# A wait on the vector engine's own semaphore between the two weighting products of each gathered tile

## The chip, the core and the metric

The kernel runs on one core of one Trainium2 chip. The metric is the device time of one execution in microseconds (us). The core has five engines that run side by side: TensorE (PE; its weight loads are listed as PEld), VectorE (DVE), ScalarE (ACT), GpSimd (POOL) and SyncE (SP, which only issues transfers). They are ordered by semaphores alone: an instruction may raise a semaphore when it ends, and an engine may wait until a semaphore has reached a value.

## What is computed

An image batch of shape (4, 128, 32, 32) goes through four layers in a row: a windowed attention block (L0), two deformable convolutions with a residual (L1), full attention over the 1024 pixels (L2), and attention along rows and columns (L3). The change lies in the second deformable convolution of L1, which has 3x3 = 9 taps and 64 input channels. Its sampling, cut to what matters:

```python
sy = oy + base_y            # learned offsets per pixel and tap
sx = ox + base_x
val = (gather(y0, x0) * wy0*wx0 + gather(y0, x0+1) * wy0*wx1
       + gather(y0+1, x0) * wy1*wx0 + gather(y0+1, x0+1) * wy1*wx1) * mask
out = einsum('ncphw,ocp->nohw', val, w)
```

So for each pixel and tap four neighbouring cells of 64 channels are fetched, each is multiplied by its own weight, and the four are added.

## The kernel before

The four images are four batches that share one core. For each engine a function `batch(b)` lists the work of one image as steps, and a hand-written order (`ORDERS`, a digit string per engine) says which batch takes the next step on this engine. So the order on each engine is fixed, and an engine that waits in one step holds back the steps of other batches behind it.

Each image has 1024 pixels, worked on as 8 tiles of 128 pixels (one pixel per partition). For the second deformable convolution SP writes the image four times, each copy shifted by one cell, into a table in HBM (`table2a` for even batches, `table2b` for odd ones), so that one row holds a patch of four neighbouring cells (256 numbers). POOL then fetches patches: for each tile it issues 9 indirect transfers (L574), one per tap, into `g2t`, a buffer of two slots that tiles take in turn. Before the gathers of tile t it waits (`slot_free`) until DVE has finished with tile t-2. The 72 gathers of one image are called a gather run below. The first, one-tap convolution has 8 such gathers per image (L562).

DVE works on a tile when its 9 gathers have landed (`gathered2`). It multiplies the 36 gathered vectors by their weights `w42`, in place, in two products of 18 vectors each (L1045); waits on its own semaphore `dve_own` (L1048); adds the halves of each patch into `half` (L1049), which raises `slot_free`; and adds again into `val` (L1054). PE transposes `val` (L1445), ACT copies the transposes out (L727), and after every second tile PE does the convolution proper (L1457), ACT the batch norm (L737) and DVE the activation and the residual (L1063 to L1068). When all 8 tiles are through, L2 of the same image follows (normalization, scores L1512, maxima L1096, transposes L1530, products L1538), then L3. Meanwhile the other batches' steps stand between these on every engine. PE also runs dummy matmuls between its steps (`fill`, L1228).

The two products write different halves of the tile and read nothing of one another. No wait stands between them.

Of the kernel before, what the change touches and what calls it, by code (L numbers as in the profile page):

```python
# [13 lines left out]
ALU = mybir.AluOpType  # L14
# [4 lines left out]
P = 128  # L19
# [14 lines left out]
CH = C // 2  # L34
TAPS = 9
# [74 lines left out]
class Counts:  # L110
# [5 lines left out]
    def at(self, sem, b, n=None):  # L116

        per = self.per[sem.name]
        return b * per + (per if n is None else n)
# [21 lines left out]
def build(nc, x, weights, vectors, rows, base1, base2, masks, identb_in, y):  # L141
    ctx = ExitStack()
    with ctx:
# [3 lines left out]
        def sem(name):  # L147
            return ctx.enter_context(nc.semaphore(name))
# [130 lines left out]
        def quarter(q):  # L279
            return slice(q * 2 * P, (q + 1) * 2 * P)  # L280
# [20 lines left out]
        dve_own = sem("dve_own")  # L301
# [520 lines left out]
        def _(dve):  # L822
            v = nc.vector
            own = Steps()
# [121 lines left out]
            def batch(b):  # L946
# [92 lines left out]
                for t in range(TILES):  # L1039
                    s = t % SLOTS  # L1040
                    dve.wait_ge(gathered2[s], at(gathered2[s], b, 16 * TAPS * (t // SLOTS + 1)))
                    gv = g2t[:, s, :, :].rearrange("p t (k c) -> p (t k) c", c=CH)
                    wv = w42[:, s2, t, :, :].rearrange("p t k -> p (t k)").unsqueeze(2)
                    for part in (slice(0, 2 * TAPS), slice(2 * TAPS, 4 * TAPS)):
                        last = v.tensor_tensor(gv[:, part, :], gv[:, part, :],  # L1045
                                               wv[:, part, :].to_broadcast([P, 2 * TAPS, CH]), ALU.mult)
                    last.then_inc(dve_own, 1)
                    dve.wait_ge(dve_own, own())  # L1048
                    v.tensor_tensor(half[:, :, :], g2t[:, s, :, 0:2 * CH], g2t[:, s, :, 2 * CH:],  # L1049
                                    ALU.add).then_inc(slot_free, 1)  # L1050
                    dve.wait_ge(slot_free, at(slot_free, b, t + 1))
                    if t >= 2 or b:
                        dve.wait_ge(t5_ready, at(t5_ready, b, t // 2))
                    v.tensor_tensor(val[:, t % 2, :].rearrange("p (t c) -> p t c", c=CH),  # L1054
                                    half[:, :, 0:CH], half[:, :, CH:], ALU.add).then_inc(val_ready, 1)
                    yield
                    if t % 2:
                        q = t // 2
                        xs = quarter(q)
                        dve.wait_ge(bn_ready, at(bn_ready, b, q + 1))  # L1060
                        if b >= 2 and q == 0:
                            dve.wait_ge(x4_ready, at(x4_ready, b - 2))
                        v.scalar_tensor_tensor(x3[:, s2, xs], bn[:, :], SLOPE, bn[:, :], ALU.mult,  # L1063
                                               ALU.max).then_inc(dve_own, 1)
                        dve.wait_ge(dve_own, own())
                        v.tensor_tensor(x3[:, s2, xs], x3[:, s2, xs], x2[:, s2, xs], ALU.add).then_inc(x3_ready, 1)
                        dve.wait_ge(x3_ready, at(x3_ready, b, q + 1))
                        v.bn_stats(st6[:, s2, q, :], x3[:, s2, xs]).then_inc(dve_own, 1)  # L1068
                        dve.wait_ge(dve_own, own())
                        yield  # L1070
# [70 lines left out]
                for a in range(2):  # L1141
                    for k in range(2):
                        last = v.tensor_tensor(lw[:, k, 1 - a, :, :],
                                               stat[:, k, a, :].unsqueeze(1).to_broadcast([P, TILES, TILES]),
                                               block_.unsqueeze(2).to_broadcast([P, TILES, TILES]), ALU.mult)
# [33 lines left out]
                for n in range(3, 4):  # L1179
                    last = v.tensor_copy(bd[W * n:W * (n + 1), :, W * n:W * (n + 1)],  # L1180
                                         ps[W * n:W * (n + 1), YB + 2, :].rearrange("p (u x) -> p u x", x=W))
# [8 lines left out]
                for hi in range(2):  # L1190
# [4 lines left out]
                    yield  # L1195

            batches = [batch(b) for b in range(B)]
            for _ in range(4):
                next(batches[0])
# [558 lines left out]
```

## Time and profile before

| what | us |
|---|---|
| median of three runs | 730.99 (726.35 to 734.36) |
| the profiled execution, its own time | 725.37 |
| span of the profiled execution, first to last instruction | 723.6 |
| PE busy | 601.8 (83%) |
| DVE busy | 430.7 (60%) |
| POOL busy | 345.4 (48%) |
| ACT busy | 305.9 (42%) |

The span is what the trace covers; 1.8 us of the profiled execution lie around it. Busy times are sums over stages with different limits, so that none of them says what sets the time. The chain that ended last is the view for this: it follows each instruction back to what released it. The timeline shows starts and durations, rounded to 0.01 us. In it, `x2` joins two instructions of one line that follow each other without idle time, and "issue" marks idle time in which the profile shows nothing waited for.

### The profile page before, as it was taken

The numbers are of one execution on the slowest core, as the hardware profiler recorded it, in microseconds if no ns is written. First come the engines' busy times: TensorE is split into PE (matmuls) and PEld (weight loads), VectorE is DVE, ScalarE is ACT, GpSimd is POOL, SyncE is SP. The second block draws the span as 40 slices with busy tenths as digits, with TensorE's granted clock in tenths as the row PEclk, the third lists the DMA queues.
The fourth block names the chain that finished last, engine by engine and source line by source line (L and its number), as shares of the span: only waits on it lengthen the run. The fifth ranks groups of instructions, "written<-read, shape, count | busy, mean of one in ns | idle before, by whom it ended". The sixth has DMA issues, their size and how long they took to land. (4 is left out here: it accounts for less than half of the span.)

```text
span 723.6 us, 10669 instructions
## 1 busy us (share of the span) xinstructions
PE 601.8 (83%) x4223; PEld 410.7 (57%) x4223; DVE 430.7 (60%) x895; ACT 305.9 (42%) x541; POOL 345.4 (48%) x370
## 2 busy tenths in 40 slices
PE   8796678894985998999989999889678988659974
PEld 4574345652644576665656677656445655436753
DVE  4534445646788666777876568686746656742313
ACT  2522463221452653426464555265244435115551
POOL 9200041777774277776041777772247777500000
PEclk9757777897898999999998999999799999979996
DMA  4000231333352233343223333333423333200000
GB/s 145 2 1 30 58 90 39 104 105 124 102 157 86 68 105 104 96 126 100 58 61 102 102 101 94 98 102 91 120 60 97 101 103 98 76 30 0 1 2 29
DMA packets 52121, 57.34 MB, mean 79 GB/s; under 512 B 39810, under 2 KB 40680, under 8 KB 51944
## 3 DMA queue, kind: packets, MB, share of 16 engines
q0 software_dynamic: 16224, 42.13, 19.8%
q1 hardware_dynamic: 35848, 14.55, 7.1%
q8 instruction: 33, 0.54, 0.3%
q14 instruction: 16, 0.13, 0.1%
HBM read 45.96 MB, written 10.69 MB: 78 GB/s over the span
## 5 line engine op out<-in xcount | busy, mean ns | idle before, releaser
L574 POOL DMA_INDIRECT g2t<-table2a,idx x144 | 145.4, 1010 | 87.6 <-issue 63.9
L574 POOL DMA_INDIRECT g2t<-table2b,idx x144 | 146.1, 1014 | 83.3 <-issue 83.3
L1045 DVE TENSOR_TENSOR g2t<-g2t,w 128x1152 f32<-128x1152 f32 x64 | 84.0, 1353 | 34.5 <-DMA g2t<-table2b,idx 17.9
L1228 PE MATMUL ps<-identb 128*128 128x512 bf16 x373 | 98.4, 396 | 6.7 <-DMA identb<-in_identb 2.6
L562 POOL DMA_INDIRECT g1t<-table,idx x32 | 32.8, 1024 | 110.7 <-DMA table<-y 101.9
L1538 PE MATMUL ps<-va,paT 128*128 128x128 f32 x512 | 64.6, 279 | 6.9 <-ACT paT L771 6.9
L1538 PEld LDWEIGHTS ps<-va,paT 128*128 128x128 f32 x512 | 60.1, 192 | 14.7 <-ACT paT L771 10.1
L1512 PE MATMUL ps<-ka,qa 128*128 128x512 f32 x128 | 62.3, 611 | 0.5 <-DVE x L1102 0.5
L1096 DVE TENSOR_REDUCE nmx<-ps 128x1 f32<-128x1024 f32 x32 | 39.0, 1218 | 39.6 <-PE ps L1512 39.5
L1228 PEld LDWEIGHTS ps<-identb 128*128 128x128 bf16 x373 | 35.9, 101 | 46.1 <-issue 7.1
L771 ACT COPY paT<-ps 128x512 f32<-128x512 f32 x64 | 36.7, 587 | 53.2 <-PE ps L1530 52.8
L1445 PE MATMUL ps<-wt,val 128*128 128x128 f32 x128 | 21.9, 298 | 31.7 <-DVE val L1054 31.3
L1457 PE MATMUL ps<-valT,wt 128*128 128x256 f32 (+1 forms) x160 | 44.9, 421 | 2.7 <-ACT valT L732 2.7
L727 ACT COPY valT<-ps 128x512 f32<-128x512 f32 x32 | 18.7, 584 | 63.2 <-PE ps L1445 63.0
L1530 PE MATMUL ps<-wt,pa 128*128 128x128 f32 x256 | 37.8, 275 | 7.7 <-ACT pa L763 3.6
L1049 DVE TENSOR_TENSOR half<-g2t 128x1152 f32<-128x1152 f32 x32 | 43.5, 1358 | 1.1
L763 ACT ACTIVATE pa<-ps,nmx 128x1024 f32<-128x1024 f32 x32 | 35.8, 1119 | 17.1 <-DVE nmx L1096 17.1
L1530 PEld LDWEIGHTS ps<-wt,pa 128*128 128x128 f32 x256 | 29.8, 140 | 21.6 <-issue 14.6
L1445 PEld LDWEIGHTS ps<-wt,val 128*128 128x128 f32 x128 | 15.9, 150 | 39.3 <-issue 19.7
L1457 PEld LDWEIGHTS ps<-valT,wt 128*128 128x128 f32 (+1 forms) x160 | 30.3, 206 | 14.0 <-issue 5.6
L1307 PE MATMUL ps<-k,q 64*128 64x128 f32 x256 | 33.0, 329 | 4.0 <-ACT vb L449 2.4
L1307 PEld LDWEIGHTS ps<-k,q 64*128 64x128 f32 x256 | 30.1, 229 | 9.5 <-issue 8.7
(231 smaller groups left out, 1042.9 us busy)
## 6 DMA issues: line engine op xcount, KB each, us to landing
table<-y SPq DMA_DIRECT2D x16, 256.0 KB, 4.0
g2t<-table2a,idx POOLq DMA_INDIRECT x144
g2t<-table2b,idx POOLq DMA_INDIRECT x144
x<-in_x SPq DMA_DIRECT2D x4, 512.0 KB, 3.8
table2a<-y SPq DMA_DIRECT2D x8, 256.0 KB, 3.7
table2b<-y SPq DMA_DIRECT2D x8, 256.0 KB, 3.7
out<-yo SPq DMA_DIRECT2D x4, 512.0 KB, 3.1
wt<-in_weights SPq DMA_DIRECT2D x1, 1218.5 KB, 6.1
```

The lines of the kernel that those rows point to most:

```text
L574: g.indirect_dma_start(out=g2t[:, t % SLOTS, tap, :], out_offset=None, in_=table2[b % 2], in_offset=bass.IndirectOffsetOnAxis(ap=idx2[:, b ...
L771: sc.copy(paT[:, m % 2, 4 * hf:4 * hf + 4, :], ps[:, apT_bank(b, hf), :].rearrange("p (t k) -> p t k", k=P)).then_inc(a_pT_sb, 1)
L1045: last = v.tensor_tensor(gv[:, part, :], gv[:, part, :], wv[:, part, :].to_broadcast([P, 2 * TAPS, CH]), ALU.mult)
L1049: v.tensor_tensor(half[:, :, :], g2t[:, s, :, 0:2 * CH], g2t[:, s, :, 2 * CH:], ALU.add).then_inc(slot_free, 1)
L1096: v.tensor_reduce(nmx[:, s:s + 1], banks(as_bank(b, m), 2), AX_X, ALU.max, negate=True).then_inc(a_max, 1)
L1228: mm(ps[:, bank, :].rearrange("p (n k) -> p n k", k=P), identb[:, :], identb[:, :].unsqueeze(1).to_broadcast([P, BANK // P, P]), start=Tru ...
L1307: last = mm(ps[:, s_bank(b, g) + jj, P * w:P * (w + 1)], q2[r, GW * g + w, :, :].rearrange("p e s -> p (e s)"), k2[r, GW * g + w, :, :].re ...
L1445: last = tr(ps[:, GB, P * k:P * (k + 1)], val[:, t % 2, P * k:P * (k + 1)], ident)
L1457: last = mm(ps[:, GB, 0:2 * P], wcol("conv2", k * C, (k + 1) * C)[0:r, :], valT[0:r, k, :], start=(k == 0), stop=(k == TPAIRS - 1))
L1512: last = mm(ps[:, as_bank(b, m) + hf, :], qa[:, P * m:P * (m + 1)], ka[:, half_of(hf)], start=True, stop=True)
L1530: last = tr(ps[:, apT_bank(b, hf), P * t:P * (t + 1)], pa[:, m % 2, px], ident)
L1538: last = mm(ao_at(b, m), paT[:, m % 2, t, :], va[:, t, :], start=(t == 0), stop=(t == TILES - 1))
```

## The change

The first product now raises `dve_own` too, and DVE waits for it before it starts the second. The wait between the second product and the addition stays. That is one more signal and one more wait for each of the 32 tiles of the four images.

```diff
                     for part in (slice(0, 2 * TAPS), slice(2 * TAPS, 4 * TAPS)):
-                        last = v.tensor_tensor(gv[:, part, :], gv[:, part, :],
-                                               wv[:, part, :].to_broadcast([P, 2 * TAPS, CH]), ALU.mult)
-                    last.then_inc(dve_own, 1)
-                    dve.wait_ge(dve_own, own())
+                        v.tensor_tensor(gv[:, part, :], gv[:, part, :],
+                                        wv[:, part, :].to_broadcast([P, 2 * TAPS, CH]), ALU.mult).then_inc(dve_own, 1)
+                        dve.wait_ge(dve_own, own())
                     v.tensor_tensor(half[:, :, :], g2t[:, s, :, 0:2 * CH], g2t[:, s, :, 2 * CH:],
                                     ALU.add).then_inc(slot_free, 1)
```

## Rows read from the trace of the kernel before

**Rows 1.** The page, part 4: shares of the chain that ended last, by line.

```profile
POOL g2t L574 17%; PE ps L1538 3%; PE ps L1512 2%; PE ps L1457 1%; PE ps L1598 1%; PE ps L1530 1%; PE ps L1483 1%; DVE g2t L1045 1%; DVE g1t L1017 1%; DMA table2b<-y 1%; DMA table2a<-y 1%; PE ps L1585 1%; DMA g1t<-table,idx 0%; PE ps L1649 0%; PE ps L1381 0%
```

**Rows 2.** The chain in order of time: start us, us, what.

```profile
394.25 0.94 POOL g2t L574
...
463.53 1.09 POOL g2t L574
...
467.70 2.64 DVE g2t L1045 x2
...
532.60 0.94 POOL g2t L574
...
629.73 2.64 DVE g2t L1045 x2
```

**Rows 3.** The four gather runs: stretch, its us, POOL's busy time in L574 (count).

```profile
123.53:217.28 93.75, 72.11 (x72) 0.87 0.41 117
247.61:341.59 93.98, 72.34 (x72) 0.98 0.35 106
394.25:489.15 94.90, 73.26 (x72) 0.97 0.33 99
532.60:627.93 95.33, 73.70 (x72) 0.98 0.33 98
sum 377.96, POOL 291.42; mean POOL 72.85
```

**Rows 4.** Line L574: ns min/median/max; then POOL's idle time before it, us, times.

```profile
L574 POOL DMA_INDIRECT g2t<-table2a,idx x144: 940/946/2067, 123.5 to 488.2; - x144
...
  issue: 147.2, 287
```

**Rows 5.** POOL's timeline, 443 to 449 us: start us, us, engine, line [idle before].

```profile
443.95 2.07 POOL L574 DMA_INDIRECT g2t<-table2a,idx  x1 [0.30 <-issue]
446.32 0.96 POOL L574 DMA_INDIRECT g2t<-table2a,idx  x1 [0.31 <-issue]
447.59 1.09 POOL L574 DMA_INDIRECT g2t<-table2a,idx  x1 [0.30 <-issue]
```

**Rows 6.** DVE's timeline in the same stretch.

```profile
443.85 2.62 DVE L1045 TENSOR_TENSOR g2t<-g2t,w 128x1152 f32<-128x1152 f32 x2
446.50 1.36 DVE L1049 TENSOR_TENSOR half<-g2t 128x1152 f32<-128x1152 f32 x1
447.89 0.76 DVE L1054 TENSOR_TENSOR val<-half 128x576 f32<-128x576 f32 x1
```

**Rows 7.** The same, from 445.21 us on: the second product alone.

```profile
445.12 1.35 DVE L1045 TENSOR_TENSOR g2t<-g2t,w 128x1152 f32<-128x1152 f32 x1
```

**Rows 8.** Line L1045: ns min/median/max; then DVE's idle time before it, us, times.

```profile
L1045 DVE TENSOR_TENSOR g2t<-g2t,w x64: 1347/1351/1360, 136.3 to 631.0; 128x1152 f32<-128x1152 f32 x64
...
  DMA g2t<-table2b,idx: 17.9, 9
  DMA g2t<-table2a,idx: 16.2, 7
```

**Rows 9.** POOL's timeline at the end of the first gather run.

```profile
217.58 0.95 POOL L562 DMA_INDIRECT g1t<-table,idx  x1 [0.30 <-issue]
...
220.08 1.15 POOL L562 DMA_INDIRECT g1t<-table,idx  x1 [0.30 <-issue]
```

**Rows 10.** Timeline, 459 to 467 us: tile 4 leaves its slot, tile 6 enters it.

```profile
462.44 1.36 DVE L1049 TENSOR_TENSOR half<-g2t 128x1152 f32<-128x1152 f32 x1
...
466.17 0.95 POOL L574 DMA_INDIRECT g2t<-table2a,idx  x1 [0.30 <-issue]
```

**Rows 11.** Line L1445: PE's idle time before it, us, times.

```profile
  DVE val L1054: 48.3, 17
```

**Rows 12.** Two stretches: us, PE busy (count), granted clock share, DMA share, GB/s.

```profile
277.10:280.50 3.40, 3.40 (x8) 0.50 0.41 113
281.00:288.00 7.00, 7.00 (x72) 1.00 0.38 109
```

## The prediction

> **What bounds the kernel now.** I read the page's chain of work that ended last, first its shares by line, then its pieces in order of time, because busy shares average over stages with different limits. By line, the gathers of the second deformable convolution (L574, on POOL) lead it with 17%; the next line has 3% [rows 1]. In order of time, the chain runs along POOL from 394.25 to the gather at 463.53, hands over to the product pair at 467.70, comes back to POOL at 532.60 and stays there until the last pair at 629.73 [rows 2]. The pieces shown reach back to 363.5 us only, so of the first two gather runs the chain itself says nothing.
>
> Next, the stretches of the four runs. Each holds 72 gathers, and its length is their busy time plus 71 gaps of 0.305 us: 72.11 + 71 x 0.305 = 93.8 for the first, which lasts 93.75 [rows 3]. The gap is the row's 0.30 "issue" [rows 5]. So within a run POOL never waits for a free slot: it sets the pace, and DVE follows. DVE's side says the same: 16 of the 32 product pairs find DVE idle, waiting for gathered data, 34.1 us in all [rows 8].
>
> The last view is the timeline of both engines around one tile, since what the change does to POOL is decided there. A gather takes 0.946 us in the median but up to 2.07 [rows 4]. The one at 443.95 takes 2.07 while the pair begins at 443.85 [rows 5, 6]. The first product ends at 443.85 + 1.35 = 445.20, the second runs from 445.12 to 446.47 [rows 7, 8]. The gather ends at 446.02, inside the second product. Held for 2.07 - 0.946 = 1.12 us up to 445.20, it must have come to need something DVE was holding at 445.20 - 1.12 = 444.08, that is 0.13 us after its start. It was let through when the first product ended, though the second had already begun. The next two gathers fit the same reading. The one at 446.32 needs it at 446.45, the second product ends at 446.47, and it takes 0.96, hardly held. The one at 447.59 needs it at 447.72, the addition ends at 446.50 + 1.36 = 447.86, and it takes 1.09, held 0.14 [rows 5, 6]. I found this triple in every pair that overlaps gathers: 7 in each run, and in the first run an eighth, whose pair holds a gather of the next image (1.15 us at 220.08) [rows 9].
>
> **The change, part by part.** Nothing is removed or moved. Each of 32 pairs gets one signal and one wait.
>
> The signal on the first product: both products have the same durations now, 1.347 to 1.360 us, and only the second raises a semaphore [rows 8]. I cost it at nothing.
>
> The wait on DVE: without one, the second product starts before the first has ended; the pair takes 2.62 us where two times 1.351 would be 2.70, an overlap of 0.08 [rows 6, 8]. With a wait, as between second product and addition today, the next starts 446.50 - (443.85 + 2.62) = 0.03 after the end [rows 6]. The wait so costs 0.08 + 0.03 = 0.11 us per pair, 32 x 0.11 = 3.5 us of DVE's time. Bounds: the same boundary in the same place gives the upper end; the lower is zero.
>
> Here a rule of the Trainium skill speaks against the row. "VectorE: DVE Perf Modes", section "The DRAIN you can't avoid", tells of eight copies that took the same time with a semaphore after each as with one after the last, so that a semaphore costs nothing extra. By it the sum is zero and the time stays at 725.4 on the profiled execution's own scale; the row's overlap of 0.08 and gap of 0.03 differ from it, and I go by the row.
>
> What stands behind the waiting instruction: on DVE the second product, the addition that frees the slot, the addition into `val`, and whatever the hand-written order puts next, such as another batch's maxima. PE waits for `val` in 17 places, 48.3 us in all [rows 11].
>
> The wait and POOL: the hold of the first product is unchanged, for that product keeps its start and its end. The second product now ends 0.11 later, at 446.58 in the example. The gather that needs DVE to let go at 446.45 is then held 0.13 instead of 0.02 and takes about 1.08 instead of 0.96. All behind it moves by 0.11: the addition, the third gather and its 0.14. So POOL, which has no slack inside a run, loses the same 0.11 per overlapped pair as DVE. The slots give no further wait: tile 4 leaves its slot at 462.44 + 1.36 = 463.80, and the gathers of tile 6 start at 466.17, 2.4 us later [rows 10].
>
> The sum along the path. Third run: the chain leaves POOL at the sixth pair (467.70), so 5 pairs slow POOL and 1 lies on the path itself, 6. Fourth run: 7 and the last, 8 [rows 2]. First run: the next image's first-convolution gathers follow at once (0.30 at 217.58), so 8 pairs slow POOL [rows 9]. Second run: 7 and its last pair, 8; I take this by the likeness to the fourth, as the chain does not reach it. That is 30 pairs of 32: 30 x 0.11 = 3.3 us. With the chain shown alone it would be 14 x 0.11 = 1.5, with none hidden 3.5.
>
> On the profiled execution's own time this gives 725.37 + 3.3 = 728.7. That execution lies under all three timed runs (726.35 to 734.36, median 730.99). The mean of these four is 729.3, and 729.3 + 3.3 = 732.6. I forecast 733.0, about 0.4% above it.
>
> **The rivals.**
>
> *Hidden.* DVE's 0.11 lies in the time it waits for data, and POOL's holds do not grow with it. For it: half the pairs begin by waiting for a landing [rows 8]. Against it: a held gather ends its hold just when a DVE instruction ends, three times in a row in the example. Left are the pairs on the path itself, two in the chain shown [rows 2] and up to four: 0.2 to 0.4 us, 725.7 on its own scale, some 729.7 as a run. The skill's free semaphore would end here too.
>
> *Faster.* The pause between the products lets POOL in, as it could not where one product begins before the other ends. The Trainium skill's "GPSIMD Engine Reference", section "Key points", says that GpSimd shares its SBUF interfaces with VectorE and contends with instructions that have two SBUF inputs; so does the row's 2.07 us gather. In numbers: all gathers of L574 take 291.42 us, 288 undisturbed ones 288 x 0.946 = 272.4, so holds are worth 19.0 us [rows 3, 4]. If all vanished, 725.4 - 19.0 + 0.4 = 706.8. It decides, past 1% (7.3 us), once 7.3 + 3.3 = 10.6 of the 19.0 vanish. Against it: the gather at 443.95 is let through between two products that overlap, so the door it would open is open already.
>
> *Slower by far.* `val` comes 0.11 later, PE waits longer before L1445, and the clock granted to it falls where it would have stayed. The trace shows a stretch with 0.50 of full speed and one with 1.00 beside it, 3.4 us at the lower level with PE busy throughout; a lapse like it costs half, 1.7 us, if PE is the bound there [rows 12]. It takes 7.3 - 3.3 = 4.0 us more, so three such lapses on the path (5.1): 725.4 + 3.3 + 5.1 = 733.8, some 738 as a run. Against it: in a gather run POOL is the bound, so PE has room to lose, and 0.11 is little beside waits of 48.3 / 17 = 2.8 us.
>
> **How the numbers follow.** The forecast has 0.66, hidden 0.17, faster 0.06, slower by far 0.11. What remains open inside the forecast is how each pair's first hold falls: it lies anywhere between 0 and 1.12 us, depending on where the gather stands when the pair begins, and new phases draw it afresh. As an estimate, 28 draws with a spread of 0.33 each move the sum by 1.7 either way. The runs themselves spread by 4 to 5 us about their mean. From 729.7 (hidden) less some 3 to 738 (slower) plus 2: 727 to 740. Both signs stay within 1% in most cases, about what a measurement of this kernel can tell from no change. Faster by over 1%: 0.07 (the rival, and a little for the spread). Slower by over 1%: 0.13 (the rival, and the upper end of the forecast). Within 1%: 0.80.
>
> **What would show it.** L1045 no longer joined: the second product starts 0.03 after the first's end instead of 0.08 before. In an overlapped pair the gather behind the held one takes 1.08 instead of 0.96; POOL's busy time in L574 rises from 291.4 to some 294.5, each run by 0.8, less or more by the first holds. Wrong: 0.96 unchanged there (hidden); the longest gathers gone and L574 under 281 (faster); L574 as forecast and yet over 7 us lost, with PE's granted clock lower in the stretches where it was full (slower by far); no change in the products' starts (the signal is free).

## The result, and the profile after

The changed kernel takes 728.65 us in the median of 20 runs, the kernel before 725.00 in 20 runs beside it. The ratio is 1.0057, with a 95% interval of 1.0032 to 1.0081: 4.1 us slower (2.3 to 5.9), within 1%. The ratio takes only runs within 1.5% of their kernel's fastest, which leaves out two of the kernel before (730.99 and 734.36). The profiled executions stand the same way, 729.16 against 725.37, with spans of 727.3 and 723.6: 3.7 us more.

The four gather runs of the changed kernel (columns as in [rows 3]):

```profile
121.77:217.06 95.29, 73.66 (x72) 0.89 0.39 115
248.32:343.06 94.74, 73.11 (x72) 0.98 0.35 105
395.40:491.03 95.63, 73.99 (x72) 0.97 0.33 98
534.29:630.29 96.00, 74.36 (x72) 0.98 0.33 98
sum 381.66, POOL 295.12; mean POOL 73.78
```

Their sum went from 377.96 to 381.66, by 3.70, and POOL's busy time in L574 from 291.42 to 295.12, by 3.70 as well. So between these two executions the gather runs hold the whole loss, and in them the gathers themselves do; the gaps between gathers did not change. What lies outside the runs cancels out: 1.8 less before the first run, where TensorE's granted clock was 0.80 of full speed against 0.78, 1.4 more after the last, where it was 0.83 against 0.87, and smaller pieces between.

One tile in the timeline of the changed kernel, DVE first, then POOL, as in [rows 5] and [rows 6]. L1045 is still the products; the addition is now L1048, and the one into `val` L1053:

```profile
445.36 2.74 DVE L1045 TENSOR_TENSOR g2t<-g2t,w 128x1152 f32<-128x1152 f32 x2
448.13 1.36 DVE L1048 TENSOR_TENSOR half<-g2t 128x1152 f32<-128x1152 f32 x1
449.52 0.76 DVE L1053 TENSOR_TENSOR val<-half 128x576 f32<-128x576 f32 x1
```

```profile
445.59 1.93 POOL L574 DMA_INDIRECT g2t<-table2a,idx  x1 [0.30 <-issue]
447.82 1.09 POOL L574 DMA_INDIRECT g2t<-table2a,idx  x1 [0.31 <-issue]
449.22 1.09 POOL L574 DMA_INDIRECT g2t<-table2a,idx  x1 [0.30 <-issue]
```

The pair takes 2.74 instead of 2.62, that is 0.12 more. The first gather is held to the first product's end, as before. The second one starts at 447.82, needs DVE to let go 0.13 later, at 447.95, and the second product now lasts to 448.10: it takes 1.09 where it took 0.96. The third takes 1.09 as before. So the pair 0.96, 1.09 of [rows 5] has become 1.09, 1.09.

The chain in order of time, where [rows 2] had the two products joined:

```profile
469.34 1.37 DVE g2t L1045
470.73 1.37 DVE g2t L1045
...
632.06 1.37 DVE g2t L1045
633.45 1.37 DVE g2t L1045
```

It takes the same way as before: along POOL in the third run up to the sixth pair, again along POOL in the whole fourth run up to the last pair.

### The profile page after: what moved, and what is told of

It is laid out like the page before. It is cut to its first block and busy times, and to the rows that moved or that the text cites. A ratio compares the mean times of both kernels' runs of the same rounds, so it can differ in the third digit from the quotient of the medians.

```text
span 727.3 us, 10669 instructions
## 1 busy us (share of the span) xinstructions
PE 602.5 (83%) x4223; PEld 412.5 (57%) x4223; DVE 430.1 (59%) x895; ACT 306.0 (42%) x541; POOL 349.3 (48%) x370
## 5 line engine op out<-in xcount | busy, mean ns | idle before, releaser
L574 POOL DMA_INDIRECT g2t<-table2a,idx x144 | 147.7, 1025 | 87.6 <-issue 63.9
L574 POOL DMA_INDIRECT g2t<-table2b,idx x144 | 147.5, 1024 | 84.1 <-issue 84.1
L1045 DVE TENSOR_TENSOR g2t<-g2t,w 128x1152 f32<-128x1152 f32 x64 | 86.9, 1357 | 37.2 <-DMA g2t<-table2b,idx 18.1
L562 POOL DMA_INDIRECT g1t<-table,idx x32 | 32.8, 1024 | 108.4 <-DMA table<-y 99.6
L1456 PE MATMUL ps<-valT,wt 128*128 128x256 f32 (+1 forms) x160 | 46.5, 434 | 2.7 <-ACT valT L732 2.7
L1048 DVE TENSOR_TENSOR half<-g2t 128x1152 f32<-128x1152 f32 x32 | 43.4, 1358 | 1.1
```

What stands on the lines that cost most here:

```text
L574: g.indirect_dma_start(out=g2t[:, t % SLOTS, tap, :], out_offset=None, in_=table2[b % 2], in_offset=bass.IndirectOffsetOnAxis(ap=idx2[:, b ...
L1045: v.tensor_tensor(gv[:, part, :], gv[:, part, :], wv[:, part, :].to_broadcast([P, 2 * TAPS, CH]), ALU.mult).then_inc(dve_own, 1)
L1456: last = mm(ps[:, GB, 0:2 * P], wcol("conv2", k * C, (k + 1) * C)[0:r, :], valT[0:r, k, :], start=(k == 0), stop=(k == TPAIRS - 1))
```

## The experiments

Each was timed beside the kernel before, on the same chip. For each profile I also took the hold of a pair's first, second and third gather, that is the gather's duration less the undisturbed 0.946 us. The first is the one under way when the pair's first product ends, the other two follow it. The numbers are means over the 29 pairs that have gathers beside them (28 of them beside gathers of L574, one beside L562):

| kernel | first, ns | second | third | L574 busy, us | time against before (95%) |
|---|---|---|---|---|---|
| before | 493 | 18 | 141 | 291.4 | |
| after | 501 | 142 | 141 | 295.1 | 1.0057 (1.0032 to 1.0081) |
| longer pause | 500 | 268 | 142 | 298.4 | 1.0090 (1.0054 to 1.0126) |
| one product | 1599 | none | 143 | 322.0 | 1.0485 (1.0434 to 1.0536) |
| split addition | 542 | 18 | 8 | 289.6 | 0.9954 (0.9928 to 0.9980) |
| pieces | 351 | 17 | 9 | 284.3 | 0.9904 (0.9866 to 0.9941) |
| `val` late by 0.13 | 549 | 18 | 143 | 293.4 | 1.0026 (0.9996 to 1.0055) |
| `val` late by 0.37 | 529 | 18 | 141 | 293.6 | 1.0063 (1.0018 to 1.0108) |

With one product there is no second product to hold a gather, so the next one meets the addition and stands under "third". In the two last rows a third gather that had waited for its slot is left out.

**A longer pause.** The changed kernel, with a tiny operation and its wait put into the pause:

```diff
                     for part in (slice(0, 2 * TAPS), slice(2 * TAPS, 4 * TAPS)):
+                        if part.start:
+                            v.memset(tick[:, :], 0.0).then_inc(dve_own, 1)
+                            dve.wait_ge(dve_own, own())
                         v.tensor_tensor(gv[:, part, :], gv[:, part, :],
```

> From the kernel after: the same tiny operation with its wait between the two products, so that the pause is 0.18 longer still and the pair takes 0.30 more than in the kernel before. Theory: the gather that waits for the second product's end is held 0.30 longer than before, in 29 pairs: POOL's time in L574 rises by 28 x 0.30 = 8.4 to about 300, and the kernel loses 30 x 0.30 = 9 us against before, 1.2%. Rival (a pause between the products lets gathers through, the longer the better): L574 under the 295.2 of the kernel after, and a time under its 0.6% over before. Rival (the loss was one of the clock or of chance): no growth with the pause, 0 to 4 us.

DVE's timeline of one tile (L1049 are the products here, L1052 the addition), and POOL's beside it:

```profile
440.09 1.36 DVE L1049 TENSOR_TENSOR g2t<-g2t,w 128x1152 f32<-128x1152 f32 x1
441.52 0.06 DVE L1047 MEMSET tick<- 128x1 f32 x1
441.61 1.36 DVE L1049 TENSOR_TENSOR g2t<-g2t,w 128x1152 f32<-128x1152 f32 x1
443.01 1.36 DVE L1052 TENSOR_TENSOR half<-g2t 128x1152 f32<-128x1152 f32 x1
```

```profile
440.85 1.43 POOL L575 DMA_INDIRECT g2t<-table2a,idx  x1 [0.30 <-issue]
442.58 1.22 POOL L575 DMA_INDIRECT g2t<-table2a,idx  x1 [0.30 <-issue]
444.10 1.08 POOL L575 DMA_INDIRECT g2t<-table2a,idx  x1 [0.30 <-issue]
```

The second product starts 441.61 - 441.45 = 0.16 after the first's end instead of 0.08 before it: 0.24 more than in the kernel before, not the 0.30 assumed, since the tiny operation takes 0.06. The second gather now takes 1.22; over all pairs its hold grew from 18 to 268 ns, by 0.25. The kernel loses 6.5 us (3.9 to 9.1), where 30 x 0.24 is 7.2. The loss grows with the pause, and a longer opening lets nothing through earlier.

**One product.** From the kernel before, the boundary between the products is taken away:

```diff
-                    for part in (slice(0, 2 * TAPS), slice(2 * TAPS, 4 * TAPS)):
-                        last = v.tensor_tensor(gv[:, part, :], gv[:, part, :],
-                                               wv[:, part, :].to_broadcast([P, 2 * TAPS, CH]), ALU.mult)
-                    last.then_inc(dve_own, 1)
+                    v.tensor_tensor(gv[:, :, :], gv[:, :, :],
+                                    wv[:, :, :].to_broadcast([P, 4 * TAPS, CH]), ALU.mult).then_inc(dve_own, 1)
                     dve.wait_ge(dve_own, own())
```

> From the kernel before: the two products become one of 36 vectors, so that the boundary between them is gone. DVE should save a little: about 2304 elements in one go, 2.55 us by the slope between 576 elements (0.76) and 1152 (1.35) against 2.62 for the pair. Theory (a gather is let through only where a DVE instruction ends): the first gather is held up to 2.5 us instead of 1.3, some 1.2 us more per pair, 28 times: L574 up by about 33 to 324, and the kernel slower by some 30 us, 4%, as far as POOL stays the bound. Rival (holds do not depend on instruction boundaries, or lie off the path): faster or the same, 32 x 0.07 = 2 us at most.

One tile, DVE (L1044 is the product) and POOL:

```profile
447.03 2.56 DVE L1044 TENSOR_TENSOR g2t<-g2t,w 128x2304 f32<-128x2304 f32 x1
449.62 1.36 DVE L1047 TENSOR_TENSOR half<-g2t 128x1152 f32<-128x1152 f32 x1
```

```profile
447.77 2.64 POOL L574 DMA_INDIRECT g2t<-table2a,idx  x1 [0.30 <-issue]
450.72 1.08 POOL L574 DMA_INDIRECT g2t<-table2a,idx  x1 [0.30 <-issue]
```

DVE is 0.06 faster per pair, and the kernel 35 us slower (28.3 between the profiled executions, as the profiled one is the fastest of its four). The gather that starts at 447.77 needs DVE's release at 447.90 and gets it at the product's end, 449.59: 1.69 later, and it takes 0.946 + 1.69 = 2.64. The first hold rose by 1.11 per pair, L574 by 30.5 us and the four runs together by 30.5, from 378.0 to 408.5. This shows that a gather held beside a product is let through where that product ends, and that the sum of holds is on the path.

**The addition split,** from the kernel before, with no wait between the pieces:

```diff
-                    v.tensor_tensor(half[:, :, :], g2t[:, s, :, 0:2 * CH], g2t[:, s, :, 2 * CH:],
-                                    ALU.add).then_inc(slot_free, 1)
+                    for taps in (slice(0, TAPS - 1), slice(TAPS - 1, TAPS)):
+                        last = v.tensor_tensor(half[:, taps, :], g2t[:, s, taps, 0:2 * CH], g2t[:, s, taps, 2 * CH:], ALU.add)
+                    last.then_inc(slot_free, 1)
```

> From the kernel before: the addition that frees the slot is split into one over 8 taps (1024 elements) and one over the ninth (128), with no wait between them. DVE's pair and additions take about 0.07 us more per tile. Theory: the third gather needs DVE to let go 1.25 us after the second product's end; the first addition now ends about there (0.03 + 1.22), so its hold of 0.13 goes: L574 down by 28 x 0.13 = 3.6 to about 288, the kernel 2.5 to 3.5 us faster, 0.4%. Rival (what costs is DVE's own time): 30 x 0.07 = 2 us slower.

DVE has more to do, and the kernel is 3.3 us faster. The third hold fell from 141 to 8 ns, 0.13 for each of 29 pairs or 3.9 us. L574 fell by 1.9 only, since the first holds came out longer by 49 ns a pair (1.4 us), as they depend on where a gather stands when a pair begins, and the gathers away from the pairs took 0.4 us more.

**Pieces cut to fit,** from the kernel before:

```diff
-                    for part in (slice(0, 2 * TAPS), slice(2 * TAPS, 4 * TAPS)):
+                    for part in (slice(0, 15), slice(15, 33), slice(33, 36)):
...
+                    for taps in (slice(0, 6), slice(6, TAPS)):
+                        last = v.tensor_tensor(half[:, taps, :], g2t[:, s, taps, 0:2 * CH], g2t[:, s, taps, 2 * CH:], ALU.add)
```

> From the kernel before: products over 15, 18 and 3 vectors, with no wait between, and the addition over 6 and 3 taps, so that instruction ends fall where the gathers come to need DVE's release (each 1.25 us after the last) or soon after. DVE needs 0.14 more per tile. Theory: holds per pair down by 0.23 against before, of it 0.13 as in the split addition: L574 down by some 6.5 to 285, the kernel 5 to 6 us faster than before, 0.7 to 0.8%, and faster than the split addition. Rival (DVE's own time costs): 30 x 0.14 = 4 us slower.

It is 7.0 us faster than before (4.3 to 9.7), 716.97 in the median, and beats both kernels. L574 in this kernel, by table:

```profile
L574 POOL DMA_INDIRECT g2t<-table2b,idx x144 | 143.0, 993 | 84.8 <-issue 84.8
L574 POOL DMA_INDIRECT g2t<-table2a,idx x144 | 141.4, 982 | 87.6 <-issue 63.9 <-DVE idx L902 23.6
```

That is 284.3 in all (the two lines are rounded), 7.1 under before; the runs together went from 378.0 to 370.9, by 7.1.

**`val` late, the pair as it was.** The tiny operation and its wait stand behind the addition that frees the slot, once or three times:

```diff
                     dve.wait_ge(slot_free, at(slot_free, b, t + 1))
+                    for _ in range(3):
+                        v.memset(tick[:, :], 0.0).then_inc(dve_own, 1)
+                        dve.wait_ge(dve_own, own())
                     if t >= 2 or b:
```

> From the kernel before (no wait between the products): one tiny operation with its wait, estimated at 0.18 us from a small operation's 0.15 and a gap of 0.03, is put between the addition that frees the slot and the addition into val. DVE and val become late by 0.18 per tile, more than by the wait under study, but behind the last instruction that holds a gather. Theory (the time is lost where gathers are held until a DVE instruction ends): POOL's time in L574 stays at about 291.4, the gather runs keep their lengths, and only the pairs on the path itself count: 2 to 4 times 0.18, +0.4 to +0.7 us. Rival (lateness on DVE and of val is what costs, wherever it comes): 30 times 0.18, +5.4 us, 0.75%.

> From the kernel before: three of the tiny operations with their waits between the addition that frees the slot and the addition into val, some 3 x 0.13 = 0.39 us of lateness per tile, behind the last instruction that holds a gather (the addition into val then ends 1.18 after the slot's, and the next gather needs DVE's release at 1.25). Theory: second and third holds as in before, L574 at 291 to 294, and the pairs on the path alone, up to 4 x 0.39 = 1.6 us. Rival (lateness of val or DVE costs wherever it comes): 30 x 0.39 = 11.7 us, 1.6%.

DVE's timeline with three of them (L1046 the products, L1050 the addition, L1058 the one into `val`):

```profile
444.98 2.62 DVE L1046 TENSOR_TENSOR g2t<-g2t,w 128x1152 f32<-128x1152 f32 x2
447.63 1.36 DVE L1050 TENSOR_TENSOR half<-g2t 128x1152 f32<-128x1152 f32 x1
449.05 0.31 DVE L1054 MEMSET tick<- 128x1 f32 x3
449.39 0.76 DVE L1058 TENSOR_TENSOR val<-half 128x576 f32<-128x576 f32 x1
```

`val` starts 449.39 - 448.99 = 0.40 after the addition's end instead of 0.03, so 0.37 late. One tiny operation made it 0.13. Second and third holds stay as before in both. The time rose by 1.9 us (-0.3 to 4.0) and by 4.6 us (1.3 to 7.9). With one, the interval holds both theories. With three, it leaves the rival's 11.7 (at 0.37, 30 x 0.37 = 11.1) well outside and holds the theory's 1.6, but its middle lies three times as high. Per us of lateness on DVE, summed over 32 tiles, the loss is 4.6 / (32 x 0.37) = 0.4, against 4.1 / (32 x 0.12) = 1.1 for the wait under study and 6.5 / (32 x 0.24) = 0.8 for the longer pause.

The trace with three of them shows where its loss lies. Its gather runs take 380.6 us together, 2.7 more than before, and its span is 2.8 longer. Of the 2.7, first holds make 1.0, gathers away from the pairs 1.2, and one wait of POOL for a slot 0.5:

```profile
293.82 0.94 POOL L575 DMA_INDIRECT g2t<-table2b,idx  x1 [0.84 <-DVE half L1050]
```

This is the fifth tile of the second run. In the kernel before its slot was free 1.1 us ahead of its first gather, less than the 2.4 of [rows 10]. The trace with one tiny operation has such a wait of 0.84 too, at the fifth tile of the fourth run. So in these traces too the loss stands in the gather runs; whether the lateness brings it there or the places where gathers happened to stand, two traces do not tell.

**Six of nine gathers.** POOL is relieved by a third, DVE's work left as it was; the last three taps are not fetched and their vectors stay zero, so a part of the convolution is missing. Once without and once with the wait:

```diff
+GTAPS = 6
...
-                    for tap in range(TAPS):
+                    for tap in range(GTAPS):
                         g.indirect_dma_start(
```

> From the kernel before: 6 of the 9 gathers of each tile are issued (the last three taps keep zeros, a part of the convolution left out), all else alike, DVE's work too. It is one half of a pair with the next run, which has the wait as well. POOL would need 48 x 1.25 = 60 us and some 5 of holds per run, while PE is busy for 76 to 89 us in each of the runs of before. Both theories: POOL no longer sets the pace, it waits for slots, runs of 75 to 90 us, and the kernel 20 to 70 us faster than before.

> The same 6 of 9 gathers (the last three taps left out), with the wait between the two products as in the kernel after. Theory (the wait costs where POOL sets the pace): against the run of six gathers without the wait no more than the last pair of each run, 4 x 0.11 = 0.4 us, so 0 to 1.5. Rival (DVE's order carries the lateness to PE whatever POOL does): the same 3.3 us more, or over it.

697.17 without and 702.56 with the wait, 22 to 28 us faster than nine gathers by their ratios. Since the intervals (0.9565 to 0.9675, and 0.9639 to 0.9746) overlap, both were run again:

> The kernel with 6 of 9 gathers (the last three taps left out) and no wait between the products, a second time, beside its twin with the wait, since the first pair's intervals of half a per cent leave its difference (702.56 - 697.17 = 5.4 us) open. Both readings: again near 697.

> Its twin with the wait (the last three taps left out), a second time. If the wait costs only where POOL sets the pace: within 1.5 us of the run without it. If lateness of DVE costs as much where POOL waits for DVE's slots, because then each pair lies on the path through DVE: 30 x 0.11 = 3.3 us more, up to the 5.4 of the first pair.

697.28 and 700.18. The 12 runs of each kind have means of 696.85 and 701.23, a difference of 4.4 with an interval of 2.7 to 6.0. So my theory missed here: in time, the wait costs as much as with nine gathers. The chain by engine, and POOL's waits before L576 (the gathers) in the second run without the wait:

```profile
PE 36%; DVE 8%; ACT 4%; issue 1%; DMA 0%; ACTq 0%; DVEq 0%
```

```profile
  issue: 118.3, 175
  DVE half L1053: 75.1, 16
```

POOL has left the chain: 16 times it waits for DVE's addition to free a slot, 75.1 us in all. The products show the other side (first without, then with the wait):

```profile
L1049 DVE TENSOR_TENSOR g2t<-g2t,w 128x1152 f32<-128x1152 f32 x64 | 83.8, 1351 | 0.4
```

```profile
L1049 DVE TENSOR_TENSOR g2t<-g2t,w 128x1152 f32<-128x1152 f32 x64 | 86.7, 1355 | 1.5
```

DVE hardly ever waits for data before them (0.4 us of idle time, where [rows 8] has 34.1), so the pairs start when DVE's earlier steps let them.

In the traces the loss lies mostly in the fourth run, from its first gather to its last 83.0 us in both without the wait, 85.8 and 85.9 in those with it; the second run is 78.0 in all four, the third 86.8 without and 86.4 with the wait. The chain that ended last shows what carries it there. Three of PE's steps for another image's full attention (L1487 projections, L1534 transposes, L1516 scores), early in the fourth run, in the first pair of traces, without and then with the wait (its lines are one lower):

```profile
509.40 4.58 PE ps L1487 x8
...
520.31 0.63 PE ps L1534 x4
520.94 1.72 PE ps L1516 x4
```

```profile
510.59 5.88 PE ps L1486 x8
...
522.80 1.09 PE ps L1533 x4
523.89 2.65 PE ps L1515 x4
```

The work is the same. With the wait the three take 2.7 us more, and the granted clock is lower: 0.59 of full speed during the projections against 0.75, and 0.62 against 1.00 during the other two. The second pair of traces gives the same four clocks, and its three steps grow by 2.8. The products of that run's first tile, which stand behind these steps in DVE's order, start 14.7 us after the run's first gather instead of 12.0. So in the traces it is TensorE's clock, between its levels of 1.2 and 2.4 GHz, that carries the loss of the fourth run, and not 0.12 us per pair. Over the 12 runs of each kind the mean granted clock is 0.920 without and 0.915 with the wait. Whether the wait brings the clock down there was not tried.

## Why the prediction was right, and where it was not exact

The forecast was 3.3 us more and within 1%; measured were 4.1 (2.3 to 5.9). The time itself, forecast at 733.0, came at 728.65: its base of 729.3, from four executions, lay 4 us above the 725.0 that 20 runs gave. The range took this in.

*DVE's price of the wait* held: the pair takes 2.74 instead of 2.62, over all pairs 0.125 more, against the 0.11 summed from an overlap lost and a gap won. The signal costs next to nothing, as reckoned: the first product takes 1.357 us in the median without it and 1.358 with it. The rule from "VectorE: DVE Perf Modes", section "The DRAIN you can't avoid", in the Trainium skill, that a semaphore after each operation costs nothing extra, did not hold for these products, by 0.12 us each; its own case was a chain of eight copies, which no run here repeats.

*POOL's price* held, and this is the main step. The second hold of a pair rose from 18 to 142 ns, 29 x 0.124 = 3.6 us, while the first and the third stayed (493 and 501, 141 and 141). The single row forecast, 1.08 instead of 0.96, reads 1.09.

*The sum along the path* held in size. With the 0.125 measured it would have been 30 x 0.125 = 3.8 us. In the runs of the trace it was 1.5, 0.8, 0.7 and 0.7, forecast about 0.8 each; the second holds beside L574 rose by 0.9 in each. What is over that in the first run lies in its first holds, 3.58 us against 3.02 over 8 pairs; they depend on where the gathers stand, for which the forecast had left 1.7 open. That they nearly balance over the four runs is luck. No gather waited for a slot, as forecast: the idle time before L574 stays "issue" and one wait for indices. But the 2.4 us of margin was one tile's; the least in the kernel before is 1.1, in the second run.

*Hidden* fell: the 0.96 rows are 1.09. *Faster* fell: the longer pause let nothing more through, and taking the boundary away cost 35 us though DVE gained. "GPSIMD Engine Reference", section "Key points", in the Trainium skill agrees with the traces that POOL and DVE contend (a gather of 2.64 us beside one product, 0.946 undisturbed); what the runs add is where a hold ends, at the end of the DVE product or addition beside it, with or without a pause behind it. *Slower by far* did not come with nine gathers: the granted clock is 0.903 in both executions, and in the timed runs 0.905 with the wait, where the kernel before has 0.906 in 53 runs beside the experiments. From the last gather run to the end the clock is lower with the wait (0.83 against 0.87), but of the kernels without it four take 96.6 to 97.4 us for that stretch, where the changed one takes 97.1.

*A step that was too small or missed* is what comes beside the second holds. I put the cost of a late `val` at the pairs on the chain, four at most; with 0.37 us of lateness the time rose by 4.6 us (1.3 to 7.9), as if 12 pairs counted (4 to 21 by the interval). Its trace has 2.7 us more in the gather runs, in first holds, other gathers and a wait for a slot. And with six gathers, where POOL set no pace, my expectation of 0 to 1.5 us failed: the wait cost 4.4, and the traces have 2.7 and 2.8 us of it in PE's steps at a lower granted clock. That is the clock of *slower by far* in small, which I had priced at 1.7 us a lapse and left out of the sum. Whether a part of the 4.1 us with nine gathers goes one of these ways, beside the 3.7 us that the two traces show in the gather runs, these runs do not tell.

## What to carry to other kernels

Where gathers issued by POOL set the pace, look at the gathers that take longer than their median and at the DVE instruction that ends while they wait: the length of DVE's instructions then matters more than DVE's busy time, and a wait, a merge or a split there is priced by how far it shifts those ends. A wait between independent instructions of one engine need not be free even when it is always met: here it lost the overlap of two products, 0.12 us each time. Cutting instructions so that their ends fall where the next gather needs them gave 1% here, for more instructions and more DVE time. And when two kernels differ by the amount expected, compare their traces stage by stage, with the granted clock beside it: with six gathers the right amount came from another place.

## What was not expected of the hardware

The effect of merging two products of 1152 elements into one of 2304 was foreseen in kind, but its size is worth keeping: DVE gains 0.06 us per tile, and the kernel loses 4.85%, since a gather that comes early in the product is held to its end. The hold has its reverse: four gathers that start 0.01 to 0.02 us after a product's start pass in 0.942 to 0.946 us, and the product takes 0.05 longer instead (2.61 against 2.56 with one product), while those that start 0.06 to 0.30 after it are held to its end. So the 0.13 us after which a gather needs DVE, worked out from where holds end, does not hold for a product that has just begun. And the wait cost much the same with POOL on the chain (4.1 us) and off it (4.4), the one in held gathers, the other mostly in PE's steps at a lower granted clock.
